# Main stage: norms in column groups, compact inverse blocks, products split over two column halves, shorter Newton steps, new issue lists; experts chosen by the eight largest

### What does this kernel compute?

```python
Q, K = l2n(Q), l2n(K)                       # each head row divided by its norm
alpha = clip(sigmoid(silu(x @ Wad.T + bad) @ Wau.T + bau), 0.1, 1)
beta = sigmoid(x @ Wbeta.T + bbeta)
def step(S, t):                             # 1024 tokens in turn; per (batch, head)
    k_t, v_t, a_t, b_t = t
    S = S * a_t[:, :, None]
    kTS = einsum('bd,bde->be', k_t, S)
    return S + (b_t * k_t)[:, :, None] * (v_t - kTS)[:, None, :]
O = O_inter + A @ V                         # A: masked, decayed q k products of a chunk
O = O * rsqrt(mean(O*O, -1) + EPS) * rms_w * g
out = O @ Wo.T + bo
...
sfc = sigmoid(x @ gate_w.T) + gate_bias     # (4096, 16) scores, in 4 groups of 4
top2, _ = top_k(grp, 2); keep the 2 groups with the largest sums
_, topk_idx = top_k(where(smask, sfc, 0), 4)   # on ties the lower index wins
y = einsum('tei,ehi,te->th', silu(g) * u, down_proj, combine_w) + shared expert
```

### What does the change do?

- Norms (ss): eight products with a two-column output, each loading 128x128 of squares as weights, become four products that load a 128x32 constant and stream 256 columns into four groups of 32 output rows; ScalarE copies the result (ssc) and two transposes (sst) bring it back.
- The inverse: T and U are kept as compact 32-column blocks (Tc, Uc). The five products have 32 columns instead of 64, three of them also weights of 32x32. ScalarE makes Tc (tcm), expands U (uex), masks the first product (pm1) and writes the last block (usub2), which VectorE subtracted before.
- The products tw (inverse by residual) write heads alternately to the two halves of the output partitions; each y is then evicted in two copies.
- Newton steps of the norms (nn, onn) have fewer operations; a reciprocal replaces a square.
- gx moves from VectorE to GpSimd; one of two masks (cm) on GpSimd falls away.
- All four issue lists are new, and so are some buffer counts; the store of output rows is issued later.
- The choice of 4 of 16 experts compares no longer 16 with 16 but takes the eight largest of each tile and counts ties by a scan.

The core of the diff:

```diff
 
 PE_SLOT = (
-    ("k", 2), ("su0", 6), ("au", 2), ("ws1", 6), ("p32u", 5), ("mix8", 2), ("lo", 0), ("p32t", 5), ("op", 9), ("bg", -1), ("mix", 0), ("ss", 3),
-    ("ot", 8), ("oa", 6), ("tw1", 6), ("ob", 6), ("p64", 5), ("la", 3), ("su1", 6), ("q", 1), ("p64u", 5), ("v", 4), ("ws0", 5), ("mix", 2),
-    ("ketr", 4), ("tw0", 5), ("cum", 2), ("mix", 1), ("p32", 4),
+    ("p32t", 6), ("mix", 1), ("p64", 6), ("au", 3), ("oa", 7), ("tw1", 7), ("k", 2), ("p32u", 6), ("ob", 7), ("su1", 7), ("ketr", 5), ("p64u", 6),
+    ("ws0", 6), ("bg", -1), ("mix", 1), ("tw0", 6), ("ss", 4), ("v", 4), ("la", 4), ("su0", 6), ("q", 2), ("lo", -1), ("mix", -4), ("op", 9),
+    ("ws1", 6), ("sst", 4), ("p32", 5), ("mix8", 7), ("cum", 3), ("ot", 8),
 )
...
+    ("r0", 5), ("bgx", -2), ("vn", 4), ("orr", 6), ("sg0", 5), ("clip", 2), ("mix", -5), ("vb", 3), ("mk", 3),
 )
 ACT_SLOT = (
-    ("oc", 10), ("pm2", 9), ("csA", 2), ("osq", 10), ("qe", 5), ("mix", 6), ("um0", 8), ("dc", 7), ("bgs", 3), ("y0", 9), ("mix", 5), ("ep", 6),
-    ("em", 6), ("pm1", 8), ("ke_", 5), ("lge", 5), ("sq", 6), ("loA", 3), ("onl", 10), ("mix8", 5), ("mix", 3), ("lgl", 5), ("ote", 11), ("y1", 9),
...
+    ("mix", -2), ("pm2", 3), ("dc", 2), ("lge", 0),
...
@@ -179,7 +177,7 @@
 
 
 
-READ_OUT = {"lo": "loi", "bg": "bgx", "q": "qe", "k": "kt", "au": "lge", "v": "vb", "ss": "nx", "cum": "en", "la": "mk", "p32": "pm1", "p32t": "tsub",
...
+    low_rows = [slice(0, 32), slice(64, 96)]
+    high_rows = [slice(32, 64), slice(96, 128)]
+
     def each(out, lhs, rhs):
         for h in range(HH):
             for q in each_chunk:
-                ins = pe.matmul(out[q, h * 64:(h + 1) * 64], lhs[q, h, :], rhs[q, h, :], start=True, stop=True)
+                ins = pe.matmul(out[q, h * 32:(h + 1) * 32], lhs[q, h, :], rhs[q, h, :], start=True, stop=True)
         return ins
...
         pe.wait_ge(s["sqd"], u + 1)
         for a in range(2):
-            for hp in range(HPH):
-                ins = pe.matmul(out[:, 8 * a + 2 * hp:8 * a + 2 * hp + 2], m.sq[:, u % R_SQ, a, hp * P:(hp + 1) * P], C("two"), start=True, stop=True)
+            for y in range(2):
+                k = 32 * (2 * a + y)
+                ins = pe.matmul(out[k:k + 32, 0:2 * P], C("two"), m.sq[:, u % R_SQ, a, 2 * y * P:(2 * y + 2) * P], start=True, stop=True)
         ins.then_inc(s["p_ss"], 1)
+
+    def sst(u):
+        out = turn("sst", u)
+        pe.wait_ge(s["ssc"], u + 1)
+        for z in range(2):
+            ins = pe.transpose(out[:, z * P:(z + 1) * P], m.ssT[:, z * P:(z + 1) * P], ident)
+        ins.then_inc(s["p_sst"], 1)
 
...
     def p32(u):
         out = turn("p32", u)
-        pe.wait_ge(s["cm"], 2 * u + 1)
-        pe.wait_ge(s["um0"], u + 1)
-        each(out, m.Cm[:, u % R_CM, 0], m.Tm[:, u % R_TM]).then_inc(s["p_1"], 1)
+        pe.wait_ge(s["cm"], u + 1)
+        pe.wait_ge(s["tcm"], u + 1)
+        each(out, m.Cm[:, u % R_CM], m.Tc[:, u % R_TC]).then_inc(s["p_1"], 1)
 
     def p32t(u):
         out = turn("p32t", u)
         pe.wait_ge(s["pm1"], u + 1)
-        each(out, m.Um[:, u % R_UM], m.Pm).then_inc(s["p_2"], 1)
+        pe.wait_ge(s["uc"], u + 1)
+        for h in range(HH):
+            for lo_ in low_rows:
+                ins = pe.matmul(out[lo_, h * 32:(h + 1) * 32], m.Uc[lo_, u % R_UC, h, :], m.Pm[lo_, h, 0:32], start=True, stop=True)
+        ins.then_inc(s["p_2"], 1)
 
     def p32u(u):
         out = turn("p32u", u)
         pe.wait_ge(s["pm1"], u + 1)
-        each(out, m.Pm, m.Um[:, u % R_UM]).then_inc(s["p_3"], 1)
+        pe.wait_ge(s["uc"], u + 1)
+        each(out, m.Pm, m.Uc[:, u % R_UC]).then_inc(s["p_3"], 1)
 
     def p64(u):
         out = turn("p64", u)
-        pe.wait_ge(s["cm"], 2 * u + 2)
+        pe.wait_ge(s["lc"], u + 1)
         pe.wait_ge(s["tsub"], u + 1)
-        each(out, m.Cm[:, u % R_CM, 1], m.Tm[:, u % R_TM]).then_inc(s["p_4"], 1)
+        for h in range(HH):
+            for lo_, hi_ in zip(low_rows, high_rows):
+                ins = pe.matmul(out[hi_, h * 32:(h + 1) * 32], m.Lc[lo_, u % R_LC, h, 32:64], m.Tc[lo_, u % R_TC, h, :], start=True, stop=True)
+        ins.then_inc(s["p_4"], 1)
 
     def p64u(u):
         out = turn("p64u", u)
         pe.wait_ge(s["pm2"], u + 1)
         pe.wait_ge(s["usub"], u + 1)
-        each(out, m.Pm, m.Um[:, u % R_UM]).then_inc(s["p_5"], 1)
+        for h in range(HH):
+            for lo_, hi_ in zip(low_rows, high_rows):
+                ins = pe.matmul(out[lo_, h * 32:(h + 1) * 32], m.P2[hi_, h, :], m.Uc[hi_, u % R_UC, h, :], start=True, stop=True)
+        ins.then_inc(s["p_5"], 1)
 
...
     def tw(u, c):
         out = turn(f"tw{c}", u)
         pe.wait_ge(s[f"r{c}"], u + 1)
+        pe.wait_ge(s["uex"], 2 * u + 2)
         pe.wait_ge(s["us2"], u + 1)
         q = each_chunk[c]
         for h in range(HH):
-            ins = pe.matmul(out[q, h * 64:(h + 1) * 64], m.Um[q, u % R_UM, h, :], h8(m.V[:, u % R_V, :])[q, h, :], start=True, stop=True)
+            to = each_chunk[(c + h) % 2]
+            ins = pe.matmul(out[to, h * 64:(h + 1) * 64], m.Um[q, u % R_UM, h, :], h8(m.V[:, u % R_V, :])[q, h, :], start=True, stop=True)
         ins.then_inc(s[f"p_tw{c}"], 1)
 
     def su(u, c):
...
@@ -1046,7 +1076,28 @@
     rank_below(m.gm, m.gs, C("before4"), 4, 2)
     own.inc(dve.tensor_tensor(m.ra.rearrange("p n (g k) -> p n g k", k=4), grp, bc(m.gm, 3, 4), ALU.mult))
     own.wait()
-    rank_below(m.rb, m.ra, C("before16"), 16, K1)
+    own.inc(dve.memset(m.restart, 1.0))
+    own.wait()
+    own.inc(dve.memset(m.restart[:, :, 0], 0.0))
+    for n in range(NT):
+        own.inc(dve.max(m.top8[:, n, :], m.ra[:, n, :]))
+    own.wait()
+    fourth = bc(m.top8[:, :, K1 - 1], 2, E1)
+    own.inc(dve.tensor_tensor(m.rb, m.ra, fourth, ALU.is_equal))
+    own.inc(dve.tensor_tensor(m.rank_a, m.ra, fourth, ALU.is_gt))
+    own.wait()
+    flat = lambda v: v.rearrange("p n e -> p (n e)")
+    own.inc(dve.tensor_tensor_scan(flat(m.seen), flat(m.restart), flat(m.rb), 0.0, ALU.mult, ALU.add))
+    own.inc(dve.tensor_reduce(m.quota, m.rank_a, AX, ALU.add))
+    own.wait()
+    own.inc(dve.tensor_scalar(m.quota, m.quota, -1.0, K1 + 0.5, ALU.mult, ALU.add))
+    own.wait()
+    own.inc(dve.tensor_tensor(m.seen, m.seen, bc(m.quota, 2, E1), ALU.is_lt))
+    own.wait()
+    own.inc(dve.tensor_tensor(m.rb, m.rb, m.seen, ALU.mult))
+    own.wait()
+    own.inc(dve.tensor_tensor(m.rb, m.rb, m.rank_a, ALU.add))
+    own.wait()
     own.inc(dve.tensor_tensor(m.cmb, m.scores, m.rb, ALU.mult))
     own.wait()
     own.inc(dve.tensor_reduce(m.gs[:, :, 0], m.cmb, AX, ALU.add))
...
+    def cvm(u):
+        if u % 4 != 3:
+            return
+        g = u // 4
+        cs = m.cs[:, g % 2]
+        dve.wait_ge(s["csg"], g + 1)
+        dve.tensor_tensor(cs, cs, m.csig, ALU.mult).then_inc(s["cs"], 1)
+        dve.wait_ge(s["lsg"], g + 1)
+        dve.tensor_tensor(m.low[0:R1, g % 2], m.low[0:R1, g % 2], m.lsig[0:R1], ALU.mult).then_inc(s["low"], 1)
...
-    def gx(u):
-        E = m.E[:, u % R_E]
-        at = lambda i: E[:, 0].rearrange("p h (c i) -> p h c i", i=BLK)[:, :, :, i]
-        dve.wait_ge(s["en"], u + 1)
-        if u >= R_GM:
-            dve.wait_ge(s["k0"], u - R_GM + 1)
-            dve.wait_ge(s["st1"], u - R_GM + 1)
-        own.inc(dve.tensor_copy(m.gmid[:, u % R_GM], at(BLK // 2 - 1)))
-        own.wait()
-        own.inc(dve.tensor_tensor(m.gE[:, u % R_GM], m.gmid[:, u % R_GM], at(BLK - 1), ALU.mult))
-        dve.memset(E.rearrange("p a h (c i) -> p (a h c) i", i=BLK)[:, :, BLK // 2 - 1:BLK // 2], 1.0).then_inc(s["gx"], 1)
-
...
     def nx(u):
-        ps = bank(m.bank["ss", u])
-        dve.wait_ge(s["p_ss"], u + 1)
+        ps = bank(m.bank["sst", u])[:, 0:256].rearrange("p (z j r) -> p j z r", z=2, j=4)
+        by_head = lambda v: v.rearrange("p (y z s) -> p y z s", y=2, z=2)
+        dve.wait_ge(s["p_sst"], u + 1)
         if u >= R_ST:
             dve.wait_ge(s["ox"], u - R_ST + 1)
         if u >= 2:
             dve.wait_ge(s["nn"], u - 1)
-        own.inc(dve.tensor_scalar(m.qeps[:, u % R_ST], ps[:, 0:8], EPS1, EPS1, ALU.max, ALU.mult))
-        dve.tensor_scalar(m.mxk[:, u % 2], ps[:, 8:16], EPS1, None, ALU.max).then_inc(s["nx"], 1)
...
-        y, w, mx = m.yk[:, u % 2], m.nw[:, 0, 1], m.mxk[:, u % 2]
+        y, w, z, r_, mx = m.yk[:, u % 2], m.nw[:, 0, 1], m.nw[:, 0, 2], m.nw[:, 0, 3], m.mxk[:, u % 2]
         dve.wait_ge(s["ny"], u + 1)
         dve.wait_ge(s["bgs"], g + 1)
         if u >= R_ST:
@@ -1175,18 +1221,13 @@
             dve.wait_ge(s["v2"], u - R_ST + 1)
         if u >= 1:
             dve.wait_ge(s["nn"], u)
-        own.inc(dve.tensor_tensor(w, y, y, ALU.mult))
-        own.wait()
-        own.inc(dve.tensor_tensor(w, w, mx, ALU.mult))
-        own.wait()
-        own.inc(dve.tensor_scalar(w, w, -0.5, 1.5, ALU.mult, ALU.add))
-        own.wait()
-        own.inc(dve.tensor_tensor(y, y, w, ALU.mult))
-        own.wait()
```

(198 more changed lines are left out.)

43 lines of the change are left out of this document (17 added, 26 removed), and 9 rows, old and new, of tables (DVE_SLOT, SEMAPHORES).

### What did one profiled run look like?

How to read it: one execution, slowest core, us unless ns; L and a number is a source line. 1 busy time by engine, 2 the same in 40 slices (tenths; PEclk the granted TensorE clock), 3 DMA queues, 4 the chain that set the end, 5 groups by cost and what they waited for, 6 DMA issues and landing times. The chain is left out here.

```text
span 2537.6 us, 74658 instructions
## 1 busy us (share of the span) xinstructions
PE 2257.4 (89%) x29284; PEld 1641.5 (65%) x29284; DVE 2048.3 (81%) x4031; ACT 1300.6 (51%) x2575; POOL 1421.2 (56%) x2577
## 2 busy tenths in 40 slices
PE   5989943889999999999999999999999999999987
PEld 3777731566666666666666666666666666667766
DVE  5534477888889888988898898889998899898884
ACT  2121212756565656565656465656565666566542
POOL 0100000676577657766776677757775777577762
PEclk9666866999999999999999999999999999999997
DMA  3000001211111111111111111111111111111100
GB/s 112 22 1 1 17 0 34 73 53 33 45 46 46 43 47 46 46 37 45 45 46 33 49 45 46 37 53 46 46 37 53 46 45 37 49 46 49 34 12 6
DMA packets 61353, 102.06 MB, mean 40 GB/s; under 512 B 8957, under 2 KB 35517, under 8 KB 60862
## 3 DMA queue, kind: packets, MB, share of 16 engines
q1 hardware_dynamic: 60302, 94.93, 12.3%
q0 software_dynamic: 704, 2.37, 0.4%
HBM read 94.90 MB, written 2.36 MB: 38 GB/s over the span
## 5 line engine op out<-in xcount | busy, mean ns | idle before, releaser
L603 PEld LDWEIGHTS ps<-work 64*64 64x64 f32 x10240 | 347.7, 135 | 131.1 <-DVE work L1261 89.8
L603 PE MATMUL ps<-work 64*64 64x64 f32 x10240 | 382.8, 222 | 49.4 <-DVE work L1261 48.9
L1771 POOL TENSOR_TENSOR work<-work 128x120 f32<-128x120 f32 (+14 forms) x960 | 376.0, 392 | 75.2
L1769 POOL TENSOR_TENSOR work<-work 128x120 f32<-128x120 f32 (+14 forms) x960 | 333.9, 348 | 75.3
L1398 ACT ACTIVATE work<-ps 128x512 f32<-128x512 f32 x200 | 119.3, 597 | 390.3 <-PE ps L812 390.3
L1784 POOL TENSOR_TENSOR work<-work 128x512 f32<-128x512 f32 x176 | 236.5, 1344 | 124.6 <-DVE work L1359 124.6
L1730 POOL TENSOR_TENSOR work<-work 128x512 f32<-128x512 f32 x64 | 67.1, 1049 | 373.0 <-PE ps L728 373.0
L812 PE MATMUL ps<-xnT,wt 128*128 128x512 f32 x400 | 218.1, 627 | 10.8 <-DVE work L1355 10.8
L802 PE MATMUL ps<-work,wt 128*128 128x512 f32 x400 | 208.6, 603 | 7.4 <-POOL work L1784 6.9
L815 PE MATMUL ps<-xnT,wt 128*128 128x512 f32 x400 | 205.5, 595 | 0.0
L1400 ACT ACTIVATE work<-work,cst 128x512 f32<-128x512 f32 (+3 forms) x248 | 176.5, 712 | 8.1
(11 more groups left out here) (232 smaller groups left out, 5308.5 us busy)
## 6 DMA issues: line engine op xcount, KB each, us to landing
wt<-in_w_mix SPq DMA_DIRECT2D x200, 192.0 KB, 2.4
work<-cw_park SPq DMA_DIRECT2D x64, 256.0 KB, 3.3
work<-cw_park SPq DMA_DIRECT2D x32, 224.0 KB, 3.3
work<-cw_park SPq DMA_DIRECT2D x32, 192.0 KB, 3.1
work<-cw_park SPq DMA_DIRECT2D x32, 160.0 KB, 2.8
work<-cw_park SPq DMA_DIRECT2D x32, 128.0 KB, 2.9
work<-cw_park SPq DMA_DIRECT2D x32, 96.0 KB, 2.8
xres<-in_x SPq DMA_DIRECT2D x4, 512.0 KB, 7.6
```

What stands on the lines that cost most here:

```text
L603: ins = pe.matmul(out[q, h * 64:(h + 1) * 64], lhs[q, h, :], rhs[q, h, :], start=True, stop=True)
L1769: own.inc(pool.tensor_tensor(prod[:, :, 0:k, :], bc(Lsub[:, :, j + 1:16, j], 3, 4), bc(X16[:, :, j, :], 2, k), ALU.mult))
L1771: ins = pool.tensor_tensor(X16[:, :, j + 1:16, :], X16[:, :, j + 1:16, :], prod[:, :, 0:k, :], ALU.subtract)
```

### How fast was the old version?

| | |
|---|---|
| time, median of 3 runs | 2535.31 us (2533.59 to 2539.89) |
| the profiled execution | 2540.3 us, span 2537.6 us |
| mean granted TensorE clock | 0.937 |
| busy: TensorE matmul / weight load | 2257.4 us (89%) / 1641.5 us (65%) |
| busy: VectorE / ScalarE / GpSimd | 2048.3 (81%) / 1300.6 (51%) / 1421.2 us (56%) |
| matmul instructions | 29284 |

### Faster or slower?

The kernel now needs 3.9% more time.

The changed kernel took 2633.24 us (2630.33 to 2640.16, 4 runs) against 2534.45 us of the kernel before in the same comparison: 1.039 times as long, interval 1.036 to 1.042. The profiled execution took 2635.4 us, its span is 2633.6 us, the mean granted clock 0.869 (before 0.937). Forecast were 2325 us; it is slower.

The account below looks back on a forecast made before the run. TensorE was taken to stay the only bound in the main stage. From 2535 us, 180 us for TensorE's saving and 32 us for the gate section were subtracted, giving about 2325 us, range 2230 to 2425 us.

Parts of the forecast that it names:

- what TensorE loses: Main stage: TensorE's work falls by 2.6 to 3.4 us per unit; 2.8 us counted for 64 units, 180 us.
- the products tw: Main stage, TensorE: 69 ns an instruction becomes 41 by alternating halves, 0.9 us less over 32 instructions.
- the five inverse products: Main stage, TensorE: 37 ns each becomes 25 to 30 ns, saving 1.2 to 2 us per unit.
- the norms: Main stage, TensorE: weight loads of about 2 us per unit give way to some 1.4, saving 0.5.
- the gate section: Gate section, VectorE alone: five operations go, near 43 us; maxima, scan and small operations add 10 to 12; some 32 saved.
- VectorE's relief: Main stage: VectorE loses masks, gx, subtractions and some Newton steps, about 5.5 us per unit, and falls to 23 us.
- ScalarE and GpSimd: Main stage: ScalarE gains about 1.5 us per unit and ends near 21; GpSimd stays near 22.
- TensorE alone stays the bound, and little of its saving is taken back: Main stage: TensorE still sets the pace, so 2.8 us per unit counts for 64 units, 180 us.
- The other way round: TensorE waits at in-order queue heads; over 3.5 us per unit would give 2550 us; chance of slower 0.04.
- The named hops: Extra hops through ScalarE (ssc, uex, two copies per y), named with new lists and three shared banks as making TensorE wait.

### Why was the prediction wrong?

**The main cause.** The new issue lists closed a ring through two in-order queues, and its length, not an engine's work, sets the unit. On GpSimd the multiplication v2 came to stand in front of the 13 us solve, and a mixture multiplication behind it. v2 waits for the products ob on TensorE (the second part of the unit's output); TensorE can't reach ob before its down product, which waits for that mixture multiplication. The turn took 33.9 us in the trace, against 32.4 us per unit before and 27.3 us per unit once the ring was opened. With v2's wait moved from ob to oa, the products just ahead that alone read its buffer, the kernel took 2449 us instead of 2633, 0.965 of the kernel before. So this one wait is worth 184 us, more than the whole measured loss of 99 us. Even so the kernel stays 124 us above the forecast: GpSimd then waits 2 us for the product p64 in the turn looked at, a shorter ring of the same kind, and TensorE still 2.2 us per unit at the down product.

**The clock in the ring.** The stall of TensorE at the down product, 3.7 us in the turn looked at and at most 5.2, is followed by products at half speed (granted clock 0.50, so 1.2 instead of 2.4 GHz): 2.07 us for a down product, against 1.02. They lie on the ring themselves. With the stall filled by products that nobody reads, the same kernel took 2538 us, and the unit fell from 34.0 to 32.0 us. Some 95 us of the loss are the clock's. The Trainium skill, "TensorE: Matmul & The Clock Gate", section "Part 1: The HAM clock gate", says that the throttled state is the default and that activity releases it. By that rule work in the stall should help, and the traces agree: granted clock 0.99 with the filler, 0.90 without.

**Right: what TensorE loses.** The forecast was 2.6 to 3.4 us per unit. With the ring opened (v2 waiting for oa, and only a third of the solve's steps made) TensorE was busy 27.2 us per unit (1198.87 us for 44 units), against 30.4 before: 3.2 us. By terms, each as busy us of the group over units: the products tw fell from 2.25 to 1.44 (forecast 0.9 saved), the five inverse products from 5.9 to 4.4 (forecast 1.2 to 2 saved, at 25 to 30 ns an instruction; it was 27), the norms from 2.0 of weight loads to 1.1 of products and transposes (forecast 0.5 saved). The products tw have their old size; an instruction fell from 69 to 44 ns when its neighbours came to write to the other half of the output partitions. The Trainium skill, "TensorEngine Tiling (Array Packing)", section "Key Properties", states that different tiles can load weights and multiply in parallel; the numbers agree, though no run changes this alone.

**Right: the gate section.** 32 us were forecast, 36 measured: five operations of 8.7 us went, and 32 maxima of 16 took 2.5 us together. The forecast calls each of the five 9.4 us; that was the sum of a large instruction (8.7) and a small one (0.7), and its 43 us is five times 8.7.

**Right, but worth nothing: VectorE's relief.** It was forecast to fall from 28.7 to 23 us per unit; it was busy 869.35 us for 35 units, 24.8 us, and 22.6 us with the ring opened. It didn't matter, since VectorE set nothing. ScalarE and GpSimd came out as forecast, 20.7 and 21.3 us per unit.

**The step that failed.** It was "TensorE alone stays the bound, and little of its saving is taken back". The forecast was a unit of 29.6 us, 27.6 of work and the old 2.0 of idle time; measured were 34.3 us, 30.0 of work, since part of it ran at the lower clock, and 4.3 idle, 3.9 of them at the down product. The step was concluded from busy shares: all others had 4 us of room or more per unit. A busy share says nothing of the length of a cycle that crosses engines. I read the four lists as a matter of order and took the 2 us of idle time per unit over from the old lists. The way to see it in advance was in the diff: follow from each long operation (the solve) what stands before and behind it in its queue, what those wait for, and how much TensorE work lies between. v2, solve and multiplication are 16.3 us; from the down product to ob are 17.6 us at the clock as granted.

**The other way round was named, but priced as unlikely.** The prediction told of waits at the heads of TensorE's queue, with 3.5 us per unit as the turning point and 2550 us, and gave slower 4 in 100. The measured wait at the down product was 3.9 us per unit, but the releaser was GpSimd, not the hops through ScalarE or the shared banks. What was missing from that price was the clock, which made the work itself longer. The named hops were cheap: all other waits of TensorE came to 13.5 us in 1200 in the changed kernel, and to 1.1 us with the ring open.

**What stays open.** How long the unit would be with the complete solve and the ring fully out of it wasn't measured; with four steps of fifteen left out (and v2 still waiting for ob) it was 29.4 us and the kernel took 2396 us, with v2's wait moved and the solve complete 30.8 us. Nor do the runs tell whether the old lists would suit the new operations in a better fitting: the one tried took 2705 us, with TensorE waiting at tw for the block that moved to ScalarE.

### What carries over to other kernels?

Where engines run fixed lists and meet by semaphores, the unit can't be shorter than the longest of each engine's work and each cycle through several queues; sum the longest such cycle around the longest operation before counting on a lighter engine. Let a wait for a free buffer name the last reader of that buffer and nothing later: here one such name was worth 184 us of 2633. And price a stall of TensorE with what follows it at half the clock, if that lies on the same cycle.

### What did the runs show of the hardware that was not expected?

The price of a stall of some 4 us was half as much again: the three groups of products behind it (down, output, ws) took 5.1 us instead of 2.9. Giving TensorE 3.1 us of useless work (2.7 us in the trace) in each unit made the kernel 95 us faster.

The small Newton operations on VectorE, 128x8 elements, are not all of one price. L1346, L1349 and L1351 (they belong to onn) took 0.87 to 0.95 us on average in the changed kernel, and 0.17 to 0.27 us with the old lists. The trace shows what decides. Of the 64 executions of L1349 in the changed kernel, the 61 that began while GpSimd ran an operation of 128x512 took 0.91 to 0.96 us, and the 3 that began beside an idle GpSimd 0.17 us; of L1351 it is 50 with 0.97 to 0.98 us and 14 with 0.17. The slow ones all ended some 20 ns after the GpSimd operation did, as if they had been held until it was over:

```profile
1230.35 1.10 POOL L1828 TENSOR_TENSOR work<-work,cst 128x512 f32<-128x512 f32 x1
```

```profile
1230.53 0.95 DVE L1349 TENSOR_TENSOR work<-work 128x8 f32<-128x8 f32 x1
```

Not every small operation is held: with the ring opened, five executions of L1211, which reads PSUM, took 0.17 us in the middle of such a GpSimd operation. In the changed kernel the three operations cost VectorE 2.7 us per unit, 0.7 with the ring opened; that is most of the 2.2 us by which it was busier.

Weights of 32x32 with 32 columns took 21 to 22 ns per instruction (31.2 us for 1440), those of 64x64 with 32 columns 35 ns (99.8 us for 2846), and those of 64x64 with 64 columns 37 ns in the kernel before (219.7 us for 5952). Halving the columns alone gave almost nothing; most of the saving came with the smaller weights.
